# A selective-scan and mixture-of-experts kernel: the first four-tap projection two steps sooner, the sums a step later with more places, and a first norm that waits for x alone

## What was changed

The rings of states and of even decays get a fifth place, that of B and C rows a sixth. The sum of a step is issued three steps behind the scan and not two; the row loads go out four steps ahead and not three; gate, turns, output and routing move a step later. The first `u` tile of a segment moves from step 0 to step 14 of the segment before, two steps sooner, the second from step 1 to step 0. `z` is computed in its own segment (steps 4 and 5) and `gate` has one buffer. At the start x's statistics wait only for x, the tap weights are made behind them, and the weights of each direction have a semaphore of their own. `x1T` and `raw` share the memory of other tiles, with waits for that. The diff, cut:

```diff
-ROWS = 5
+ROWS = 6
+STATES = 5
+DECAYS = 5
...
-FINISH = {2: ("turn", 0), 3: ("turn", 1), 5: ("out", 0)}
-PREPARE = {0: ("u", 0), 1: ("u", 1), 3: ("z", 0), 4: ("z", 1), 8: ("xdbl", 0), 10: ("dt", 0), 11: ("dt", 1)}
-GATE, SESSION, ROWS_OUT, SOFT, SUM, SKIP, ODD = 1, 6, 10, 12, 13, 13, 14
+FINISH = {3: ("turn", 0), 4: ("turn", 1), 6: ("out", 0)}
+PREPARE = {0: ("u", 1), 4: ("z", 0), 5: ("z", 1), 8: ("xdbl", 0), 10: ("dt", 0), 11: ("dt", 1)}
+GATE, SESSION, ROWS_OUT, SOFT, SUM, SKIP, ODD = 2, 6, 10, 12, 13, 13, 14
 B_TURN, DTU_TURN = 9, 15
-NEXT_TURN = {29: 0, 30: 1, 45: 2, 46: 3}
-ROUTE = {12: ("best", 0), 13: ("comb", 0)}
-ROUTE_TILES = {10: [("x1T", 0), ("x1T", 1)], 11: [("logits", 0)], 13: [("rank", 0)]}
+EARLY_U = 14
+NEXT_TURN = {29: 0, 30: 1, 54: 2, 55: 3}
+ROUTE = {13: ("best", 0), 14: ("comb", 0)}
+ROUTE_TILES = {11: [("x1T", 0), ("x1T", 1)], 12: [("logits", 0)], 14: [("rank", 0)]}
 WEIGH = {46: 0, 50: 1, 54: 2, 58: 3}
 MIX = {51: 0, 58: 1}
 NORMS = {
-    6: [("stats", -1, 1)], 7: [("spread", -1, "mid")], 8: [("root", -1, "mid"), ("newton", -1, "mid")], 9: [("apply", -1, 1)],
+    7: [("stats", -1, 1)], 8: [("spread", -1, "mid")], 9: [("root", -1, "mid"), ("newton", -1, "mid")], 10: [("apply", -1, 1)],
...
-SP_EVENTS = {1: ("store", -3), 12: ("res_load", 0), 52: ("xn_load", 2)}
+SP_EVENTS = {1: ("store", -3), 13: ("res_load", 0), 56: ("xn_load", 2)}
...
-        tiles.append((name, (seg + 1) // NSEG, (seg + 1) % NSEG, i))
+        tiles.append((name, 0, seg, i) if name == "z" else (name, *following_of(seg), i))
+    if local == EARLY_U:
+        tiles.append(("u", (seg + 2) // NSEG, (seg + 2) % NSEG, 0))
...
-    events = [("row_load", *at(k + 3))]
+    events = [("row_load", *at(k + 4))]
...
-        events.append(("zsilu", *following))
+        events += [("zsilu", 0, seg), ("ucsilu", *following)]
...
-    events += [("drive0", *at(k + 1)), ("last", 0, k), ("sum", *at(k - 2))]
+    events += [("drive0", *at(k + 1)), ("last", 0, k), ("sum", *at(k - 3))]
...
+def state_of(q, k):
+
+    return (q * STEPS + k) % STATES
+
+
+def decay_of(q, k):
+
+    return (q * STEPS + k) % DECAYS
...
-        gate = sb("gate", [P, 2, CB, DI])
+        gate = sb("gate", [P, CB, DI])
...
-        decay0 = sb("decay0", [P, 4, CH])
+        decay0 = sb("decay0", [P, DECAYS, CH])
...
-        state = sb("state", [P, 4, NH, CH])
+        state = sb("state", [P, STATES, NH, CH])
...
-        x1T = sb("x1T", [P, L])
+        x1T = y_back[:, 0:BLK, :].rearrange("p i d -> p (i d)")
...
-            (ident[:], a["ident"]), (flip[:], a["flip"]), (prio[:], a["prio"]),
+            (ident[:], a["ident"]), (flip[:], a["flip"]),
             (gamma[:], a["gamma"].rearrange("(p o) -> p o", o=1)), (beta[:], a["beta"].rearrange("(p o) -> p o", o=1)),
         ]
+        way_loads = []
         for i, d in enumerate(DIRS):
-            mamba_loads += [
+            way_loads += [[
...
             for dst, src in mamba_loads:
                 sp.dma_start(dst, src).then_inc(mamba_loaded, 16)
+            for i in range(2):
+                for dst, src in way_loads[i]:
+                    sp.dma_start(dst, src).then_inc(way_loaded[i], 16)
...
                 elif name == "u":
+                    if q == 0 and c == 0 and i == 0:
+                        pe.wait_ge(way_loaded[d], 16 * len(way_loads[d]))
+                        pe.wait_ge(taps_ready, d + 1)
+                    bank_wait(pe, TILE_AT["xnT", q, s])
                     claim()
...
-            pe.wait_ge(taps_ready, 2)
...
-                wait(act, scan_ready, NH * (q * STEPS + k - 4) + 1)
-                act.activation(decay0[:, k % 4, :], dt[:, s % 2, 0, :], ACT.Exp,
+                wait(act, scan_ready, NH * (q * STEPS + k - DECAYS) + 1)
+                act.activation(decay0[:, decay_of(q, k), :], dt[:, s % 2, 0, :], ACT.Exp,
...
+            def rates():
+
+                for i in range(2):
+                    act.wait_ge(way_loaded[i], 16 * len(way_loads[i]))
+                act.activation(a_exp[:], a_log[:], ACT.Exp).then_inc(a_ready, 1)
+                act.wait_ge(a_ready, 1)
+                act.activation(a_neg[:], a_exp[:], ACT.Copy, scale=-1.0).then_inc(a_ready, 1)
+                act.wait_ge(a_ready, 2)
...
+                if (name, q, s, i) == ("u", 0, 0, 0):
+                    rates()
...
-                    wait(act, dtu0_ready, q * NSEG + s)
-                    wait(act, dtu_ready, q * NSEG + s)
+                    wait(act, *((dtu_ready if i else uc0_ready), q * NSEG + s))
...
-            act.activation(a_exp[:], a_log[:], ACT.Exp).then_inc(a_ready, 1)
-            act.wait_ge(a_ready, 1)
-            act.activation(a_neg[:], a_exp[:], ACT.Copy, scale=-1.0).then_inc(a_ready, 1)
-            act.wait_ge(a_ready, 2)
...
+            def tap_weights():
+
+                for i in range(2):
+                    dve.wait_ge(way_loaded[i], 16 * len(way_loads[i]))
+                    dve.tensor_tensor(in_u[:, i], taps(i).rearrange("p e t -> p t e"),
+                                      state[:, 2 + i, 0:1, 0:DI].to_broadcast([P, TAPS, DI]), ALU.mult).then_inc(taps_ready, 1)
...
+                if which == 0 and q == 0:
+                    tap_weights()
...
-                    wait(dve, summed, q * STEPS + k - 3)
+                    wait(dve, summed, q * STEPS + k - STATES + 1)
...
-            dve.wait_ge(mamba_loaded, 16 * len(mamba_loads))
-            for i in range(2):
-                dve.tensor_tensor(in_u[:, i], taps(i).rearrange("p e t -> p t e"),
-                                  state[:, 2 + i, 0:1, 0:DI].to_broadcast([P, TAPS, DI]), ALU.mult).then_inc(taps_ready, 1)
```

More of the change, by code:

```diff
@@ L107 @@
 SCRATCH_TILES = ("u", "z", "xdbl", "dt", "turn", "out", "xnT", "x1T", "logits", "rank", "fold", "g", "h", "bT", "dT", "drv", "mix")
+SILUS = ("silu", "zsilu", "ucsilu")
 BY_VECTOR = ("out", "rank", "h", "mix")
@@ L240 @@
 TILE_AT = {(e[0], b + e[1], e[2]): n for (b, e), n in TILE_NO.items() if e[0] in ("fold", "g", "h")}
-TILE_AT.update({("mix", b + e[1], e[3]): n for (b, e), n in TILE_NO.items() if e[0] == "mix"})
+TILE_AT.update({("u", b + e[1], *e[2:]): n for (b, e), n in TILE_NO.items() if e[0] == "u"})
+TILE_AT.update({(e[0], b + e[1], e[3]): n for (b, e), n in TILE_NO.items() if e[0] in ("mix", "logits", "xnT")})
 MADE = {(e[0], b + e[1], e[2]): (b, e) for b, e in TILE_NO if e[0] in ("bT", "dT", "drv")}
@@ L412, in build @@
         bias = sb("bias", [ROWS3, RING, BIAS], BF16)
-        raw = sb("raw", [E * HB, BIAS])
+        raw = x1[0:E * HB, 0, 0:BIAS // P, :].rearrange("p i d -> p (i d)")
         cut = sb("cut", [E * HB, 3, BIAS], BF16)
@@ L434, in build @@
         mamba_loaded, ffn_loaded = sem("mamba_loaded"), sem("ffn_loaded")
+        way_loaded = [sem(f"way_loaded_{i}") for i in range(2)]
         x_loaded, res_loaded, rows_ready, stored = (sem(n) for n in ("x_loaded", "res_loaded", "rows_ready", "stored"))
@@ L513, in build @@
                 (xproj[:, i, :, 0:BC], a[d + "xproj_w"][:, R:R + BC].rearrange("(h p) r -> p h r", p=P)),
-            ]
+            ]]
         ffn_loads = [
-            (wg[:], a["Wg"]), (bg[:], a["bg"].rearrange("(o e) -> o e", o=1).to_broadcast([P, E])),
+            (prio[:], a["prio"]), (wg[:], a["Wg"]), (bg[:], a["bg"].rearrange("(o e) -> o e", o=1).to_broadcast([P, E])),
         ]
@@ L653, in sum_states @@
                     for h in range(NH):
-                        mm = pe.matmul(y_acc[:, i, h * P:(h + 1) * P], state[:, k % 4, h, i * P:(i + 1) * P],
+                        mm = pe.matmul(y_acc[:, i, h * P:(h + 1) * P], state[:, state_of(q, k), h, i * P:(i + 1) * P],
                                        ident[:], start=False, stop=(n == N - 1), is_transpose=True,
@@ L710, in scratch_tile @@
                         mm = pe.transpose(bank[:, at * P:(at + 1) * P],
-                                          gate[:, s % 2, j, i * P:(i + 1) * P], (flip if d else ident)[:])
+                                          gate[:, j, i * P:(i + 1) * P], (flip if d else ident)[:])
                 elif name == "out":
@@ L904, in z_silu, with u_silu @@
                     left_wait(act, b, ("z", off, s, i))
-                act.activation(gate[:, s % 2], gate[:, s % 2], ACT.Silu)
+                act.activation(gate[:], gate[:], ACT.Silu)
+            def u_silu(b, off, s):
                 for i in range(2):
-                    left_wait(act, b, ("u", off, s, i))
+                    bank_wait(act, TILE_AT["u", b + off, s, i])
                 act.activation(uc[:], uc[:], ACT.Silu).then_inc(uc_ready, 1)
@@ L943, in evacuate @@
                 elif name == "u":
-                    wait(act, dtu0_ready, q * NSEG + s)
-                    wait(act, dtu_ready, q * NSEG + s)
+                    wait(act, *((dtu_ready if i else uc0_ready), q * NSEG + s))
                     act.activation(uc[:, i, :], bank, ACT.Identity, bias=conv_b[:, d, i:i + 1]).then_inc(left, 1)
                 elif name == "z":
```

(27 more changed lines are left out.)

## The computation

```python
def _mamba(x, in_w, conv_w, conv_b, xproj_w, dt_w, dt_b, A_log, D, out_w):
    u, z = split(einsum('bld,ed->ble', x, in_w))
    u = silu(conv_of_4_taps(u) + conv_b)
    x_dbl = einsum('bld,ed->ble', u, xproj_w)
    dt = softplus(einsum('blr,dr->bld', x_dbl[..., :DT_RANK], dt_w) + dt_b)
    dA = exp(dt[..., None] * A)              # 256 channels x 16 states
    dBu = dt[..., None] * Bm[:, :, None, :] * u[..., None]
    h_t = dA_t * h_(t-1) + dBu_t;  y_t = einsum('bdn,bn->bd', h_t, C_t)
    y = (y + u * D) * silu(z)
    return einsum('bld,ed->ble', y, out_w)

x = layernorm(x + x + mamba_fwd(norm(x)) + mamba_bwd(norm(x)[:, ::-1])[:, ::-1])
x = layernorm(x + experts(x))   # top 2 of 8, hidden 512, silu gate
```

## Baseline

| what | value |
|---|---|
| median of 3 runs | 2621.19 us (2609.75 to 2621.7) |
| profiled execution: its own time / its span | 2617.99 us / 2616.3 us |
| busy: PE, DVE, ACT, POOL | 2155.8 (82%), 1882.6 (72%), 1946.2 (74%), 1971.9 (75%) us |
| mean granted TensorE clock | 0.899 |
| 1000 to 1600 us: PE, DVE, ACT, POOL busy | 517.14, 458.16, 477.27, 474.67 of 600 us |
| 0 to 60 us | filling: the first scan starts at 59.82 us |
| 2400 to 2616 us: PE, POOL busy | 170.60, 53.51 of 216 us |

### One profiled run, no edit

How to read it: one execution, slowest core, us unless ns; L and a number is a source line. 1 busy time by engine, 2 the same in 40 slices (tenths; PEclk the granted TensorE clock), 3 DMA queues, 4 the chain that set the end, 5 groups by cost and what they waited for, 6 DMA issues and landing times. The chain is left out here.

```text
span 2616.3 us, 41617 instructions
## 1 busy us (share of the span) xinstructions
PE 2155.8 (82%) x12906; PEld 1596.8 (61%) x12906; DVE 1882.6 (72%) x2557; ACT 1946.2 (74%) x3638; POOL 1971.9 (75%) x1394
## 2 busy tenths in 40 slices
PE   3777667988889888889888888888888898788994
PEld 1555545666666666567666566666665666667763
DVE  2999987778777787787877787777777778775211
ACT  4888766887787878888778878778778877776342
POOL 2999889777978778886878768787788868795312
PEclk8889787998999989989899889999889988999897
DMA  4444435656566656566556655665566665665662
GB/s 144 154 156 167 133 131 198 199 190 187 186 208 204 186 190 193 183 209 190 183 188 205 186 186 176 211 205 180 188 202 192 198 189 176 200 199 175 199 199 70
DMA packets 325644, 478.42 MB, mean 183 GB/s; under 512 B 32024, under 2 KB 207408, under 8 KB 325424
## 3 DMA queue, kind: packets, MB, share of 16 engines
q1 hardware_dynamic: 317232, 458.97, 55.2%
q0 software_dynamic: 8192, 16.79, 2.0%
HBM read 445.82 MB, written 29.83 MB: 182 GB/s over the span
## 5 line engine op out<-in xcount | busy, mean ns | idle before, releaser
L1085 POOL TENSOR_TENSOR state<-state,rows_bc 128x1024 f32<-128x1024 f32 x512 | 1204.6, 2359 | 171.2 <-DVE last L1265 148.8
L654 PE MATMUL y_acc<-ident,state 128*128 128x128 f32 x4096 | 589.9, 291 | 187.5 <-POOL state L1085 187.4
L654 PEld LDWEIGHTS y_acc<-ident,state 128*128 128x128 f32 x4096 | 499.8, 151 | 240.0 <-POOL state L1085 219.0
L1257 DVE TENSOR_TENSOR_SCAN state<-decay,last,drive 128x512 f32<-128x512 f32 x400 | 501.0, 1274 | 103.1 <-ACT decay L841 39.9
L1257 DVE TENSOR_TENSOR_SCAN state<-decay,drive 128x512 f32<-128x512 f32 x400 | 477.3, 1215 | 72.1 <-ACT decay L841 55.8
L1074 POOL TENSOR_TENSOR drive<-dtu,rows_bc 128x512 f32<-128x512 f32 x288 | 367.6, 1277 | 95.5 <-DMA rows_bc<-bc_rows 92.6
L793 PE MATMUL scratch<-xsT,w 128*128 128x128 f32 x2704 | 413.4, 299 | 0.0
L793 PEld LDWEIGHTS scratch<-xsT,w 128*128 128x128 f32 x2704 | 347.0, 201 | 92.7 <-issue 92.7
L829 ACT ACTIVATE decay<-dt,a_neg 128x512 f32<-128x512 f32 x512 | 361.9, 713 | 18.0 <-POOL dt L1092 17.4
L1234 DVE TENSOR_TENSOR drive<-dtu,rows_bc 128x512 f32<-128x512 f32 x512 | 349.2, 682 | 4.4 <-DMA rows_bc<-bc_rows 1.4
L1279 DVE TENSOR_TENSOR hg<-scratch,g_act 128x512 f32<-128x512 f32 x184 | 125.6, 683 | 242.0 <-PE scratch L793 226.3
(11 more groups left out here) (153 smaller groups left out, 2992.7 us busy)
## 6 DMA issues: line engine op xcount, KB each, us to landing
rows_bc<-bc_rows SPq DMA_DIRECT2D x512, 512.0 KB, 4.3
w<-in_W SPq DMA_DIRECT2D x522, 256.0 KB
xs<-x_sorted SPq DMA_DIRECT2D x184, 64.0 KB, 3.9
y_sorted<-ys SPq DMA_DIRECT2D x88, 128.0 KB, 3.7
rows_bc<-in_W SPq DMA_DIRECT2D x30, 256.0 KB
xn<-in_x SPq DMA_DIRECT2D x8, 512.0 KB, 6.8
res<-in_x SPq DMA_DIRECT2D x8, 512.0 KB, 6.3
out<-x SPq DMA_DIRECT2D x8, 512.0 KB, 5.2
```

Source lines behind the costliest of these rows:

```text
L654: mm = pe.matmul(y_acc[:, i, h * P:(h + 1) * P], state[:, k % 4, h, i * P:(i + 1) * P], ident[:], start=False, stop=(n == N - 1), is_trans ...
L1085: pool.tensor_tensor(state[:, k % 4], state[:, k % 4], rows_bc[:, row(q, k), 1:2, :].to_broadcast([P, NH, CH]), ALU.mult).then_inc(product ...
L1257: dve.tensor_tensor_scan(state[:, k % 4, h, :], decay, drive, last[:, n, h:h + 1] if s % NC else 0.0, ALU.mult, ALU.add).then_inc(scan_rea ...
```

## Forecast, written ahead of the run

The prediction took the filling, a plain chain, and the 512 steps behind it, where no engine is full and engines wait for each other, to set the end: 2620 - 12 - 41 = 2567 us, range 2520 to 2608 us.

## Timing with the edit

About level: a run takes 0.37% less time than it did.

The changed kernel took 2606.89 us (median; 2602.78 to 2615.87), the kernel before 2615.45 us (2607.66 to 2627.38) beside it. The ratio is 0.9963, with a 95% interval of 0.9952 to 0.9975: a real gain, but of 8.6 us where 53 were forecast. The size of the gain was missed.

A forecast was written before the change was run, and what follows sets the result against it.

The forecast's parts named there:

- the term for the 512 steps: Steady steps: looser waits give 1.9%, 41 us over 2200 us, counting only half of the gate's wait, 11.2 us in 600.
- its strongest case against itself: Step 14: first four-tap tile holds a scratch bank, turned drives wait; 2 us in 32 segments costs 64 us, about 2670 us.
- Filling: Start of the kernel: x's statistics no longer wait behind the weights, so the chain ends at 19.7 us, 12 us sooner.
- The gate's wait: VectorE in front of the gate, waiting 22.5 us in 600 for the last sum: should mostly go with the later sum.
- TensorE behind GpSimd's product: TensorE waiting 26.8 us in 600 for GpSimd's product before a sum: should mostly go with the sum a step later.
- the rows: GpSimd waiting 32.3 us in 600 for rows of B and C: a sixth place lets a row leave a step sooner.

## Looking back

### Why the prediction was wrong

**The main cause.** The kernel got 8.6 us faster (2615.45 to 2606.89, ratio 0.9963) and not 53, because the change also put the routing of the expert layer a step later, and that costs 34 us of the missing 44: the changed kernel with the second norm and the routing alone put back by a step took 2572.94 us, ratio 0.9837 (0.9794 to 0.9879). The step that failed is the term for the 512 steps, 41 us. It was half of VectorE's 22.5 us of waiting in front of the gate, scaled to the whole run, and it had no term for the routing that moved along. Its reason failed too: it held that the sum a step later would loosen that wait and so give the gain, and the later sum gave nothing that can be measured (2572.94 us with it, 2565.45 without). The gain of the steps came from the first four-tap tile two steps sooner, 52 to 55 us, which the prediction took as its strongest case against itself, a loss of 64 us. So it is luck in good part that 2572.94 lies near the 2567 of the forecast.

**How the routing costs it.** The routing is three runs of short VectorE operations, each run a chain in which one operation needs the last: the two best experts ("best"), the weights ("comb"), and the slots, the rows' places in the experts' tiles. A step's time here is from the end of one product of GpSimd to the end of the next. Before, VectorE in sequence 4 (start us, duration us, idle before in brackets; "best" is 1234.24 to 1237.6, "comb" from 1241.75, slots from 1247.52 to 1250.3; 0.15 us lines are the reductions that release GpSimd):

```profile
1234.24 0.23 DVE L1344 TENSOR_TENSOR logits<-logits,bg 128x64 f32<-128x64 f32 x1 [3.73 <-ACT logits L968]
...
1237.42 0.22 DVE L1350 TENSOR_TENSOR chosen<-first,second 128x64 bf16<-128x64 f32 x1
1237.55 1.21 DVE L1257 TENSOR_TENSOR_SCAN state<-decay,drive 128x512 f32<-128x512 f32 x1
...
1241.75 2.27 DVE L1355 TENSOR_SCALAR wsum<-ratio 128x8 f32<-128x8 f32 x1 [0.62 <-ACT ratio L1031]
...
1245.27 2.33 DVE L1257 TENSOR_TENSOR_SCAN state<-decay,drive 128x512 f32<-128x512 f32 x2
1247.52 0.20 DVE L1313 TENSOR_TENSOR over<-scratch,steps 128x64 f32<-128x64 f32 x1
...
1250.17 0.17 DVE L1331 CAST slots<-slots_f 128x16 uint32<-128x16 f32 x1
...
1251.49 0.15 DVE L1265 TENSOR_REDUCE last<-state 128x2 f32<-128x2 f32 x1
...
1255.29 0.15 DVE L1265 TENSOR_REDUCE last<-state 128x2 f32<-128x2 f32 x1
```

and GpSimd in the same stretch:

```profile
1239.30 2.37 POOL L1092 TENSOR_TENSOR dt<-pre,dt 128x1024 f32<-128x1024 f32 x1 [5.88 <-ACT dt L931]
1241.62 2.37 POOL L1085 TENSOR_TENSOR state<-state,rows_bc 128x1024 f32<-128x1024 f32 x1
...
1251.72 2.37 POOL L1085 TENSOR_TENSOR state<-state,rows_bc 128x1024 f32<-128x1024 f32 x1 [5.17 <-DVE last L1265]
...
1255.52 2.35 POOL L1085 TENSOR_TENSOR state<-state,rows_bc 128x1024 f32<-128x1024 f32 x1 [0.20 <-DVE last L1265]
```

"best" ran while GpSimd had nothing to do: it stood 5.88 us for ScalarE's dt (the softplus of the next segment). Only "comb" and the slots lengthened a step, and both the same one (GpSimd's 5.17 us of waiting, step 14 with 10.1 us). After the change, VectorE:

```profile
1216.73 1.22 DVE L1307 TENSOR_TENSOR_SCAN state<-turned_decay,scratch 128x512 f32<-128x512 f32 x1 [9.02 <-PE scratch L761]
...
1221.09 0.21 DVE L1394 TENSOR_TENSOR logits<-logits,bg 128x64 f32<-128x64 f32 x1
...
1221.59 2.11 DVE L1386 TENSOR_TENSOR first<-logits,m 128x64 f32<-128x64 f32 x1
1223.73 1.19 DVE L1387 TENSOR_TENSOR first<-first,prio 128x64 f32<-128x64 f32 x1
1224.96 0.22 DVE L1389 TENSOR_REDUCE vmax<-first 128x8 f32<-128x64 f32 x1
1225.21 1.05 DVE L1390 TENSOR_TENSOR first<-first,vmax 128x64 f32<-128x64 f32 x1
...
1227.92 0.22 DVE L1400 TENSOR_TENSOR chosen<-first,second 128x64 bf16<-128x64 f32 x1
1228.06 2.33 DVE L1307 TENSOR_TENSOR_SCAN state<-decay,drive 128x512 f32<-128x512 f32 x2
...
1231.54 0.16 DVE L1405 TENSOR_SCALAR wsum<-ratio 128x8 f32<-128x8 f32 x1
...
1234.14 1.22 DVE L1307 TENSOR_TENSOR_SCAN state<-decay,drive 128x512 f32<-128x512 f32 x1
...
1236.38 0.20 DVE L1363 TENSOR_TENSOR over<-scratch,steps 128x64 f32<-128x64 f32 x1
...
1239.03 0.17 DVE L1381 CAST slots<-slots_f 128x16 uint32<-128x16 f32 x1
...
1240.51 0.15 DVE L1315 TENSOR_REDUCE last<-state 128x2 f32<-128x2 f32 x1
```

and GpSimd:

```profile
1217.84 2.36 POOL L1131 TENSOR_TENSOR dt<-pre,dt 128x1024 f32<-128x1024 f32 x1 [8.96 <-ACT dt L959]
1221.25 2.36 POOL L1124 TENSOR_TENSOR state<-state,rows_bc 128x1024 f32<-128x1024 f32 x1 [1.05 <-DVE last L1315]
1223.57 1.27 POOL L1138 TENSOR_TENSOR dtu<-dt,uc 128x512 f32<-128x512 f32 x1
1224.92 1.26 POOL L1113 TENSOR_TENSOR drive<-dtu,rows_bc 128x512 f32<-128x512 f32 x1
1231.71 2.36 POOL L1124 TENSOR_TENSOR state<-state,rows_bc 128x1024 f32<-128x1024 f32 x1 [5.53 <-DVE last L1315]
...
1240.74 2.35 POOL L1124 TENSOR_TENSOR state<-state,rows_bc 128x1024 f32<-128x1024 f32 x1 [5.44 <-DVE last L1315]
```

dt is summed at 1217.84, and "best" begins only at 1221.09, behind it. It no longer lies under that wait, so it fills step 14 alone (GpSimd waits 5.53 us), and "comb" and the slots fall into step 15 (5.44 us). Two steps are long where one was: step 15 takes 9.0 us and not 3.8, in each of the sequences 1 to 7. With the routing back by a step it takes 3.8 us again in each of them.

"best" is also slower there, 7.06 us against 3.40 in every sequence from 2 to 6. Three operations stretch, all with two SBUF inputs, and each ends with a GpSimd instruction that was under way: 1221.59 + 2.11 = 1223.70 beside 1221.25 + 2.36 = 1223.61; 1223.73 + 1.19 = 1224.92 beside 1223.57 + 1.27 = 1224.84; 1225.21 + 1.05 = 1226.26 beside 1224.92 + 1.26 = 1226.18. The reduction between them, with one input, took its 0.22 us. The Trainium skill, page "SBUF — State Buffer", section "SBUF: two separate sides", states that VectorE and GpSimd share one pair of ports as an exclusive lock, held for a whole instruction, which a VectorE operation with two SBUF inputs wants too when the GpSimd operation reads SBUF. With that rule the trace agrees. With the routing back by a step the same operations found GpSimd idle again, 0.22 us each:

```profile
1199.96 0.23 DVE L1394 TENSOR_TENSOR logits<-logits,bg 128x64 f32<-128x64 f32 x1 [4.32 <-ACT logits L1010]
...
1200.47 0.22 DVE L1386 TENSOR_TENSOR first<-logits,m 128x64 f32<-128x64 f32 x1
...
1203.14 0.22 DVE L1400 TENSOR_TENSOR chosen<-first,second 128x64 bf16<-128x64 f32 x1
```

**The other part of its price.** The step that now holds x1T (the turned rows from which the routing's logits are made) has four tiles for three scratch banks: dt's second, two of x1T, and one of the experts. The fourth waits for a bank that ScalarE frees only behind a silu with two table loads (1204.50 to 1208.15 us). TensorE, before and behind the wait:

```profile
1203.57 1.07 PE L767 MATMUL scratch<-ident,x 128*128 128x128 f32 x8 [1.91 <-ACT dt L994]
1210.10 0.28 PE L797 MATMUL scratch<-bias,wide 12*128 12x128 bf16 x1 [5.46 <-ACT dt L994]
```

5.46 us of idle TensorE, and VectorE then waits 9.02 us for a turned drive (the first line of its rows above). With the two x1T tiles alone back by a step the kernel took 2594.24 us, ratio 0.9903 (0.9872 to 0.9934): step 13 fell from 14.8 to 11.1 us, step 15 stayed at 9.0. By these medians about 13 of the 34 us are this and 21 the later VectorE work. The split is rough, for the parts do not add up step by step: with all the routing back step 13 took 13.4 us and not 11.1.

**The granted clock has a share.** Low means here the lower of TensorE's two levels, 1.2 and not 2.4 GHz. In segment 0 of the sequences 2 to 6 the clock was low for 19.2 us before, 30.6 us after the change and 22.5 us with the routing back by a step. The mean over the traced execution was 0.899, 0.898 and 0.911, with the sums back as well 0.918, and with only the four-tap tiles back 0.889: the faster of these are also those with more clock. With the routing back, step 13 took 11.0 us in sequence 2 and 14.0 in each of the sequences 3 to 6, with the same work: the clock was low for 10.2 us of the steps 10 to 13 in the former and for 17.1 us in the latter. The 16 matmuls of the logits in the one and in the other:

```profile
586.07 1.95 PE L773 MATMUL scratch<-wg,y_back 128*128 128x8 f32 x16
...
888.90 3.58 PE L773 MATMUL scratch<-wg,y_back 128*128 128x8 f32 x16
```

Step 15 does not depend on it: 9.0 us in every one of the sequences 1 to 7 of the changed kernel, 3.8 us in every one with the routing back. How much of each difference in the totals came through the clock no run separates.

**Filling, forecast 12 us.** Right in kind, with 12 us close to the 13.3 that this part alone gave at the first product. The first scan started 16.4 us sooner: 14.8 of them at the statistics (x had landed by 5.2 us, not 7.7), 1.1 more up to the first four-tap matmul, which now stands ahead of the turned rows of the reversed direction, 0.5 behind it. The kernel before with this part alone ended its first product 13.3 us sooner, where the changed kernel's was 16.3 us sooner, and took 2605.84 us, ratio 0.9965 (0.9942 to 0.9987), so a gain stays to the end. The other 3 us go with the order of the first tiles: in the changed kernel neither the turned rows nor z stand in front of the projections that the first scan needs.

**The gate's wait, forecast to go because the sum is issued a step later.** The wait fell from 22.5 to 8.5 us in 600, but the later sum alone did not loosen it. What stood in front of the last sum was also TensorE's own work, the two four-tap tiles at steps 0 and 1, about 4 us each. With these tiles at their old steps and the sum still a step later the wait was

```profile
DVE gate L1438 <- PE y_acc L674: 27.6, 7, 4.7
```

(no less than the 22.8 with the sum back as well), and with the sum back and the early tile kept

```profile
DVE gate L1440 <- PE y_acc L676: 18.6, 7, 4.3
```

It takes both to bring it to 8.5. But they are not worth the same. The early tile saves 55 us with the sums early (2620.61 to 2565.45) and 52 with them late (2658.85 to 2606.89). The later sums, with gate and output but with the routing where it was, save nothing that can be measured: 2572.94 us with, 2565.45 without, ratios' intervals 0.9794 to 0.9879 and 0.9776 to 0.9876. They give 4.4 us in the first sequence (267.4 to 263.0), which has no expert work in it. In the later ones steps 32 to 40 take 42.6 us with them and 37.7 without (steps 38 and 39 alone 3.6 us more). The trace shows TensorE with gate, turns, z and output pressed between step 2 and the silu of step 6, but no run moved one of these alone, so that reading is argued and not shown.

**TensorE behind GpSimd's product, and the rows.** Forecast to go, and they went: 26.8 to 1.1 us and 32.3 to 0.8 us. Neither showed a gain of its own. With the routing back, the later sums brought TensorE's wait from 12.8 to 2.5 us, and the time did not fall (2565.45 to 2572.94 us). The kernel with the filling, the larger rings, z in its own segment and the smaller moves of loads and memory had no wait for the rows left in its list, and took 2620.61 us against 2605.84 for the filling alone. Counting these two waits at nothing agrees with that.

**The sum, as it came out.** Filling about -8 (2614.31 to 2605.84), rings, z and the smaller moves about +15 (to 2620.61), the early tile -55 (to 2565.45), the later sums +7 (to 2572.94, within the error), the routing a step later +34 (to 2606.89). Forecast were -12 for the first and -41 for all the steps; these came to -33 without the routing, by another cause than the one named, and the routing had no term.

### What to carry to other kernels

When a change shifts one event in a software pipeline and others move along to keep the order, price each that moved, above all short dependent operations on the engine that feeds the slowest: ask which wait they lie under now and whether they still will. A wait that goes from the list is no gain until the time between two marks of the work, here one product to the next, gets shorter; a table of that time by step, of both traces, shows in one look where a lead is won and where it is lost. Moving work away from the moment at which its engine is awaited (a four-tap tile two steps sooner, 52 to 55 us) was worth more here than giving the awaited result more slack (the later sum, nothing measurable).

### What the hardware showed that I had not expected

Fourteen short VectorE operations, all on at most 64 elements a row, took 3.40 us beside an idle GpSimd and 7.06 us beside a busy one, in every sequence from 2 to 6; the three with two SBUF inputs that met a GpSimd instruction took 1.05 to 2.11 us and not 0.22. In "comb" before the change a VectorE operation with one small input did the same: it began at 1241.75, beside a product from 1241.62 to 1243.99, and took 2.27 us. VectorE's drive on 512 elements a row, one of whose two inputs lies in PSUM, was not stretched: one of 0.67 us ran from 1261.20 inside a product of 2.37 us from 1260.37. And a gain of 13.3 us at the first product, plain in the trace, was only some 8 us in the medians of the runs with nothing else changed, whose interval (0.9942 to 0.9987) holds 3 to 15 us.
